# Attention and mixture-of-experts on one core: x of the last two tiles joins in PSUM, and the routing chain is put in another order

**Trace summary.** The page is one execution under the profiler, slowest core; times in us unless marked ns, Lnnn a source line. Parts: engine busy times, 40 slices in busy tenths (PEclk is TensorE's granted clock), DMA queues, the critical chain, the costliest instruction groups (busy, mean ns, idle before and its releaser), DMA issues.

```text
span 163.6 us, 2686 instructions
## 1 busy us (share of the span) xinstructions
PE 126.2 (77%) x663; PEld 89.8 (55%) x664; DVE 102.3 (63%) x280; ACT 72.6 (44%) x166; POOL 102.6 (63%) x103
## 2 busy tenths in 40 slices
PE   4379949999999997500989999999999999970000
PEld 1174614656656654400627888988889888850000
DVE  0683899799999999587974544444544445320372
ACT  2637329894654310056502554655456555550000
POOL 7853856999999999200087477777777764452000
PEclk9956996999999999655579999999999999996555
DMA  4949955164665500005123312333323351012885
GB/s 115 279 84 335 346 164 196 32 177 122 216 192 125 203 0 0 4 28 168 62 64 92 104 64 96 114 96 110 100 96 99 99 116 68 34 64 84 270 312 167
DMA packets 17752, 20.86 MB, mean 128 GB/s; under 512 B 2288, under 2 KB 16144, under 8 KB 17744
## 3 DMA queue, kind: packets, MB, share of 16 engines
q1 hardware_dynamic: 14112, 13.37, 26.7%
q0 software_dynamic: 2400, 6.56, 13.5%
q10 hardware_dynamic: 1232, 0.84, 1.7%
HBM read 15.62 MB, written 5.14 MB: 127 GB/s over the span
## 4 chain that ended last, share of the span: by engine, by line
PE 63%; DVE 14%; DMA 7%; POOL 5%; issue 4%; ACT 3%; SPq 1%; POOLq 0%
PE x_banks L1074 7%; PE x_banks L1075 7%; PE x_banks L1076 7%; PE Z L956 6%; PE Z L958 5%; PE Z L957 5%; DMA oT<-choice_rows 3%; PE Z L1074 3%; PE Z L1076 3%; PE Z L1109 3%; PE Z L1075 3%; PE x_banks L1088 3%; PE x_banks L981 3%; DVE terms L629 3%; PE x_banks L923 3%
## 5 line engine op out<-in xcount | busy, mean ns | idle before, releaser
L453 POOL DMA_INDIRECT terms<-xn_rows,src_tok x23 | 22.9, 996 | 21.4 <-DVE src_tok L632 14.7
L471 POOL DMA_INDIRECT choice_rows<-terms,dst_row x23 | 22.7, 986 | 14.5 <-ACT terms L601 9.6
L425 POOL TENSOR_TENSOR w_lo<-w_raw,w_hi 128x1536 fp32r<-128x1536 f32 x8 | 27.6, 3460 | 3.0 <-ACT w_hi L518 3.0
L629 DVE TENSOR_TENSOR terms<-Z,qx 128x640 f32<-128x640 f32 (+1 forms) x32 | 20.5, 688 | 5.0 <-PE Z L958 4.8
L304 POOL TENSOR_TENSOR kv<-kx 128x640 f32<-128x640 f32 x15 | 18.6, 1260 | 5.5 <-PE Z L958 3.3
L629 DVE TENSOR_TENSOR C<-x_banks,C 128x256 f32<-128x256 f32 x23 | 9.8, 424 | 19.0 <-ACT C L587 19.0
L1074 PE MATMUL x_banks<-w_hi,xh 128*128 x46 | 20.0, 434 | 0.0
L1076 PE MATMUL x_banks<-w_hi,xl 128*128 x46 | 18.2, 396 | 0.0
L1075 PE MATMUL x_banks<-w_lo,xh 128*128 x46 | 18.2, 395 | 0.0
L629 DVE TENSOR_TENSOR xl<-x_banks,xh 128x256 fp32r<-128x256 f32 x23 | 9.8, 424 | 13.4 <-ACT xh L581 13.4
L587 ACT ACTIVATE C<-x_banks 128x256 f32<-128x256 f32 x23 | 8.8, 384 | 19.3 <-PE x_banks L1076 19.3
(11 more groups left out here) (151 smaller groups left out, 251.9 us busy)
## 6 DMA issues: line engine op xcount, KB each, us to landing
toep<-kpad SPq DMA_DIRECT2D x16, 128.0 KB, 4.3
w_raw<-in_L_ffn_Wg SPq DMA_DIRECT2D x8, 256.0 KB, 4.2
w_raw<-in_L_ffn_Wu SPq DMA_DIRECT2D x8, 256.0 KB, 4.4
w_raw<-in_L_ffn_Wd SPq DMA_DIRECT2D x8, 256.0 KB, 4.9
xn_rows<-Q SPq DMA_DIRECT2D x4, 256.0 KB, 2.1
C<-choice_rows SPq DMA_DIRECT2D x4, 256.0 KB, 4.4
oT<-choice_rows SPq DMA_DIRECT2D x4, 256.0 KB, 5.5
C<-in_ctx SPq DMA_DIRECT2D x6, 128.0 KB, 4.4
```

Of the source, the lines that this page charges most:

```text
L425: nc.gpsimd.tensor_tensor(w_lo[:, e, :], w_raw[:, s, :], w_hi_f[:, e, :], ALU.subtract).then_inc(s_lo, 1)
L453: pool.indirect_dma_start(rows[:, k % 4, :], None, xn_d, bass.IndirectOffsetOnAxis(ap=src_tok[:, k:k + 1], axis=0)).then_inc(s_gath[k % 4] ...
L471: pool.indirect_dma_start(y_d, bass.IndirectOffsetOnAxis(ap=dst_row[:, n:n + 1], axis=0), ys[:, n % 4, :], None).then_inc(s_scat[n % 4], 16)
L629: return nc.vector.tensor_tensor(dst, a, b, op)
```

**Old kernel.**

- median of three runs: 163.89 us (163.68 to 163.95)
- the profiled execution: 165.64 us
- its span: 163.6 us, mean granted clock 0.87
- busy TensorE, VectorE, ScalarE, GpSimd: 126.2, 102.3, 72.6, 102.6 us
- chain that ended last: TensorE 63%, VectorE 14%, DMA 7%, GpSimd 5%, ScalarE 3%

**Computes.**

```python
# x, ctx: (8, 128, 256) f32
x = x + xattn(ctx, ctx, layernorm(x), ssm_kernel, D, 8)    # long convolution of products k*v, 16 heads
xn = layernorm(x)                                          # over the last axis, eps 1e-5

probs = softmax(xn @ Wr)                                   # 8 experts
topk_w, topk_idx = top_k(probs, 2)
topk_w = topk_w / sum(topk_w)
for i in range(8):
    w_i = sum(topk_w * (topk_idx == i))
    h = silu(xn @ Wg[i]) * (xn @ Wu[i])                    # 256 wide
    output += w_i * (h @ Wd[i])
return x + output
```

**Change tried.** TensorE puts a zero and then x of tiles 6 and 7 into the PSUM banks of the last pair ahead of the attention sum, which is added to them; VectorE takes the statistics from PSUM, ScalarE normalises these two tiles from PSUM and copies them to X afterwards. Four clock matmuls stand ahead of the last attention addition. VectorE uses the counts before the last pair's root has come, and ScalarE takes this root behind four normalised tiles instead of six. The slot weights are worked out earlier on VectorE and summed on TensorE in front of the first block, in another PSUM bank, and the counts of clock matmuls behind them go from 6 and 4 to 5 and 3.

```diff
-    CLOCK0, CLOCK_C, CLOCK1, CLOCK2 = 6, 4, 6, 4
+    CLOCK0, CLOCK_C, CLOCK3, CLOCK1, CLOCK2 = 6, 4, 4, 5, 3
...
-        wslot_ps = Z1[:, 1, 0:3 * NBLK].rearrange("p (n k) -> p n k", n=3)
+        wslot_ps = Z0[:, 1, 0:3 * NBLK].rearrange("p (n k) -> p n k", n=3)
...
             def normalise(n, tiles):
-                act.wait_ge(s_shift, n + 1)
+                act.wait_ge(s_shift, n)
                 for b in range(tiles.start, tiles.stop):
-                    nc.scalar.activation(Q[:, b, :], X[:, b, :], ACT.Identity, bias=shift[:, b:b + 1],
+                    new = X1_ps[3][:, b % 2, :] if b in (6, 7) else X[:, b, :]
+                    nc.scalar.activation(Q[:, b, :], new, ACT.Identity, bias=shift[:, b:b + 1],
                                          scale=rstd[1][:, b:b + 1]).then_inc(s_xn, 1)
...
             take_root(2)
-            normalise(0, slice(0, 6))
+            normalise(1, slice(0, 4))
             take_root(3)
-            normalise(1, PAIR[3])
+            normalise(1, slice(4, 6))
+            normalise(2, PAIR[3])
+            nc.scalar.copy(X[:, PAIR[3], :], X1_ps[3]).then_inc(s_kept3, 1)
...
+            def last_statistics():
+                for b in range(2):
+                    last = nc.vector.bn_stats(stats[:, 6 + b, :], X1_ps[3][:, b, :])
+                return mark(last)
...
             shifts(slice(0, 6))
-            add_x(3)
-            settle(new_statistics(3))
-            settle(aggregate(PAIR[3], 1))
-            variance(PAIR[3], 1)
-            ln_chain = reciprocal_root(PAIR[3], 1, 3)
+            ln = last_statistics()
 
             dve.wait_ge(s_rank, 1)
             count = rank_ps[:, B, :]
-            step(tt(more[:], count.unsqueeze(2).to_broadcast([P, E, T // P]), full[:], ALU.is_gt))
+            n = mark(tt(more[:], count.unsqueeze(2).to_broadcast([P, E, T // P]), full[:], ALU.is_gt))
+            settle(ln)
+            ln = aggregate(PAIR[3], 1)
+            settle(n)
             n = mark(total(nblk[:], more[:]))
+            settle(ln)
+            variance(PAIR[3], 1)
+            settle(n)
+            step(tt(prior[:], nblk[:].unsqueeze(1).to_broadcast([P, E, E]), tri[:], ALU.mult))
+            step(total(blk0[:], prior[:]))
+            ln_chain = reciprocal_root(PAIR[3], 1, 3)
             ln = next(ln_chain)
...
```

Slots, their choice and their sum follow with the Newton steps between them, then the rounding and `shifts(PAIR[3])`. Behind `src_tok`, VectorE now waits for the exponential first and places the weights' steps between those of `owner`; `w_pay` comes before `empty`, `row_f` and `dst_row`, not behind them. On TensorE:

```diff
+            def add_last_x():
+
+                pe.wait_ge(s_qlog, NG)
+                for b in range(2):
+                    nc.tensor.matmul(X1_bank[3][:, b, 0:2 * CW], ones[:], none[:, 0:1].to_broadcast([P, 2 * CW]),
+                                     start=True, stop=False)
+                    nc.tensor.matmul(X1_ps[3][:, b, :], ident[:], X[:, 6 + b, :], start=False, stop=False)
...
                         last = nc.tensor.matmul(X1_bank[g][:, b, t * CW:(t + 1) * CW], oT[:, g, 2 * t + b, :],
-                                                fw[:, t * CW:(t + 1) * CW], start=True, stop=True)
+                                                fw[:, t * CW:(t + 1) * CW], start=g < NG - 1,
+                                                stop=g < NG - 1 or t == LT - 1)
...
             ranks(slice(0, 6))
+            add_last_x()
+            pe.wait_ge(s_qkv, H - 1)
+            keep_clock(Z0[:, 0, :], CLOCK3)
             add_attention(3)
...
             pe.reg_load(expert[0], owner[0:1, 0:1])
+            pe.wait_ge(s_wpay, 1)
+            for n in range(NT):
+                last = nc.tensor.matmul(wslot_ps.rearrange("p n k -> p (n k)"), at_row[:, n, :],
+                                        w_pay[:, n].rearrange("p n k -> p (n k)"), start=n == 0, stop=n == NT - 1)
+            last.then_inc(s_wslot, 1)
             keep_clock(Z0[:, 0, :], CLOCK2)
...
-                if c == 0:
-                    slot_weights()
...
+                    if c == 2:
+                        pe.wait_ge(s_wsb, 1)
...
-                    if c == 3:
-                        pe.wait_ge(s_wsb, 1)
...
             pe.wait_ge(s_lo, E)
-            pe.wait_ge(s_kept, NG)
+            pe.wait_ge(s_kept3, 1)
             turns(pe, turn)
```

More of the change, by code:

```diff
@@ L277, in xattn_moe_kernel @@
         s_kept = sem("s_kept")
+        s_kept3 = sem("s_kept3")
         s_owner = sem("s_owner")
@@ L795, in _ @@
             shifts(slice(0, 6))
-            add_x(3)
-            settle(new_statistics(3))
-            settle(aggregate(PAIR[3], 1))
-            variance(PAIR[3], 1)
-            ln_chain = reciprocal_root(PAIR[3], 1, 3)
+            ln = last_statistics()
             dve.wait_ge(s_rank, 1)
             count = rank_ps[:, B, :]
-            step(tt(more[:], count.unsqueeze(2).to_broadcast([P, E, T // P]), full[:], ALU.is_gt))
+            n = mark(tt(more[:], count.unsqueeze(2).to_broadcast([P, E, T // P]), full[:], ALU.is_gt))
+            settle(ln)
+            ln = aggregate(PAIR[3], 1)
+            settle(n)
             n = mark(total(nblk[:], more[:]))
-            ln = next(ln_chain)
[L807 to L815, removed]
+            settle(ln)
[4 more added lines that the diff above has]
+            ln_chain = reciprocal_root(PAIR[3], 1, 3)
+            ln = next(ln_chain)
             n = mark(nc.vector.scalar_tensor_tensor(slot[:], blk0[:].unsqueeze(1).to_broadcast([P, B, E]), float(P),
@@ L823, in _ @@
             settle(ln)
-            shifts(PAIR[3])
+            ln = next(ln_chain)
             settle(n)
             n = mark(total(slot_f[:], picked[:].rearrange("p k b e -> p (k b) e")))
+            settle(ln)
+            ln = next(ln_chain)
             settle(n)
             n = mark(nc.vector.tensor_scalar(slot_blk[:], slot_f[:], 0.5 - P / 2, SNAP, ALU.add, ALU.add))
+            settle(ln)
+            shifts(PAIR[3])
             ln = mark(tt(gap[:], top[:, :, 1], top[:, :, 0], ALU.subtract))
@@ L847, in _ @@
                 total(src_tok[:], index_ps[:, 0:2, :].rearrange("p n k -> p k n")).then_inc(s_rows, 1)
[L849 to L854, removed]
@@ L855, in _ @@
-            ln = mark(nc.vector.scalar_tensor_tensor(empty[:], count_ps[:, 0, :], 0.0, spare[:], ALU.is_equal,
-                                                     ALU.mult))
-            settle(n)
+            dve.wait_ge(s_exp, 1)
+            n = mark(nc.vector.tensor_scalar(newton[:], gap[:], 1.0, None, ALU.add))
+            tok = mark(total(tok_f[:], index_ps[:, 0:2, :].rearrange("p n k -> p k n")))
+            settle(n)
+            n = mark(nc.vector.reciprocal(wk[:, 0, :], newton[:]))
@@ new lines, in _ @@
+            ow = mark(tt(blk1[:], blk0[:], nblk[:], ALU.add))
+            settle(n)
+            n = mark(tt(wk[:, 1, :], wk[:, 0, :], gap[:], ALU.mult))
+            settle(ow)
+            ow = mark(tt(past[:], iota_b[:].unsqueeze(2).to_broadcast([P, NBLK, E]),
+                         blk1[:].unsqueeze(1).to_broadcast([P, NBLK, E]), ALU.is_ge))
+            settle(n)
+            w = wk[:].rearrange("p k b -> p (k b)")
+            n = mark(nc.vector.tensor_copy(w_part[:, :, 0], w))
+            settle(ow)
@@ L858, in _ @@
+            ow = mark(total(owner_f[:], past[:]))
+            settle(n)
+            n = mark(tt(w_left[:], w, w_part[:, :, 0], ALU.subtract))
+            settle(ow)
             nc.vector.tensor_scalar(owner[:], owner_f[:], float(E - 1), None, ALU.min).then_inc(s_owner, 1)
-            n = mark(nc.vector.scalar_tensor_tensor(row_f[:], count_ps[:, 1, :], float(T), tok_f[:], ALU.mult,
-                                                    ALU.add))
-            settle(ln)
             settle(n)
-            tt(dst_row[:], empty[:], row_f[:], ALU.add).then_inc(s_rows, 1)
@@ L865, in _ @@
[L865 to L872, removed]
             step(nc.vector.tensor_copy(w_part[:, :, 1], w_left[:]))
@@ L876, in _ @@
                w_part[:].unsqueeze(3).to_broadcast([P, NT, 3, NBLK]), ALU.mult).then_inc(s_wpay, 1)
+            dve.wait_ge(s_index, 2)
+            n = mark(nc.vector.scalar_tensor_tensor(empty[:], count_ps[:, 0, :], 0.0, spare[:], ALU.is_equal,
+                                                    ALU.mult))
+            settle(tok)
+            step(nc.vector.scalar_tensor_tensor(row_f[:], count_ps[:, 1, :], float(T), tok_f[:], ALU.mult, ALU.add))
+            settle(n)
+            tt(dst_row[:], empty[:], row_f[:], ALU.add).then_inc(s_rows, 1)
             def turn(i, c):
@@ L1057, in _ @@
             pe.reg_load(expert[0], owner[0:1, 0:1])
-            keep_clock(Z0[:, 0, :], CLOCK2)
[L1060 to L1065, removed]
+            pe.wait_ge(s_wpay, 1)
[3 more added lines that the diff above has]
+            last.then_inc(s_wslot, 1)
+            keep_clock(Z0[:, 0, :], CLOCK2)
             def split_product(dst, hi, lo, w, tiles, n):
```

**Effect.** The edit saved 0.92% of the run time.

| | before | after |
|---|---|---|
| median of 20 runs | 164.44 us (163.68 to 166.66) | 163.14 us (162.12 to 164.78) |
| profiled execution | 165.64 us | 163.96 us |
| its span, mean granted clock | 163.6 us, 0.87 | 161.8 us, 0.886 |

The ratio, in which disturbed runs are left out, is 0.9908 with a 95% interval of 0.9879 to 0.9937: 1.5 us faster (0.0092 times 164.44 us), between 1.0 and 2.0 us by the interval. The forecast was 2.5 us, and 163.14 us lies above its range. The forecast started from 163.89 us, the median of three runs; over twenty runs the same kernel has 164.44 us.

A forecast was written before the change was run, and what follows sets the result against it. A serial chain through TensorE, VectorE and ScalarE between the last head and first expert block (64 to 88 us) was taken as the bound; 1.0 + 1.5 + 0.6 - 0.6 = 2.5 us gave 161.4 us, range 160.4 to 162.6 us.

The forecast's parts named there:

- the chain from the attention addition to `src_tok`: Second gain: root taken behind four tiles comes 1.0 us sooner, counts run in the wait; slots come 1.5 us sooner.
- The step that failed: First gain, last attention addition: clock matmuls and added x cut the idle time, eight matmuls reach full clock, 1.0 us saved.
- The step on the slot weights: First block: slot weights leaving the path save 0.6 us; slot and clock matmuls now ahead cost 0.6 us, cancelling it.
- the mark to beat: Before the first block: second gather at 83.3 us, against 84.0 us for the slot and clock matmuls after the payload.
- The forecast of a faster kernel: Whole kernel: chance of faster 0.94, same 0.03, slower 0.03.
- The strongest way to a slower kernel: TensorE's pause before the payload delays the clock: two blocks lose 2 us, addition stays at half clock, 164.3 us; slower 0.03.

**Why the kernel got 1.5 us faster, and not 2.5 us.**

**The main cause of the gain: the chain from the attention addition to `src_tok` is 1.4 us shorter.** From the start of the addition to `src_tok` (the tokens that the gathers read) the kernel before took 12.17 to 12.18 us in three traces with the addition at full clock, and the changed kernel 10.77 us. The forecast had 1.5 us for this: VectorE waited for a root that ScalarE took behind six tiles, and the counts stood in a row with the layer norm's statistics. That step was right in mechanism and size. With the root alone put back behind six tiles this stretch took 11.76 us, and the median rose from 163.14 to 164.16 us; so 1.0 us comes from taking the root behind four tiles. The other 0.4 us is what is left for the counts and for x being added on TensorE, by subtraction; neither was put back alone.

**The step that failed: 1.0 us for the clock of the last attention addition.** The forecast took 2.18 us for its eight matmuls from the one trace of before and 1.19 us for the same eight at full clock, and expected the clock matmuls to turn one into the other. They did run at full clock after the change, 1.19 us. But the kernel before had it as well: traced three more times unchanged, it took 1.19, 1.20 and 1.19 us there, behind the same pause of 2.70 us. In the first trace the granted clock fell to half in that pause, at 66 to 67 us; in the second it was still 1.00 at 68 us. The first trace was of an execution of 165.64 us, while the runs printed beside it took 163.68 to 163.95 us. That gap of 1.7 us stood beside the trace and was not used; the slow addition explains 1.0 us of it. Of 53 further runs of the kernel before, 47 had a mean clock of 0.899 to 0.906, as the three traces with the fast addition have, and three had the 0.87 of the first trace. How many of the other six had a slow addition is not known, since the mean is also lowered by a dip of the clock at 8 to 16 us, which the first trace has and the three others lack. The Trainium skill ("TensorE: Matmul & The Clock Gate", section "What's actually happening") says that the monitor behind the clock gate runs freely, so the point of transition differs from run to run; the traces here agree: behind the same work the clock fell at 66.5 us in the first trace and between 68.8 and 69.3 us in the three others.

**The step on the slot weights: a net of zero was forecast, and the traces show from 0.4 us lost to 0.35 us gained.** The forecast set 0.6 us saved in the first block against 0.6 us for matmuls now ahead of it, with the second gather's landing as the mark to beat (its own figures, 84.0 less 83.3 us, give 0.7 us). In the changed kernel's trace the exchange lost 0.4 us: from `src_tok` to the third pair of transposes took 8.40 us against 7.96 us. The saving was as large as read (from the first product to the third pair of transposes 1.49 us, 2.06 us in the kernel before), but what the clock matmuls pushed back was not only a transpose that waits for the second gather. Block 0's transposes moved from 4.49 to 5.47 us behind `src_tok`, and behind them stand a copy on ScalarE and a subtraction on VectorE, so the first product moved from 5.90 to 6.91 us. That is 1.0 us where 0.6 us was forecast. In three other traces with the slot matmuls in front (one without the four clock matmuls ahead of the addition, one with the root behind six tiles, one with block 0's transposes ahead of the three clock matmuls) the clock came up 2.9 to 3.6 us behind `src_tok` and not 5.5 us, the slot matmuls took 0.72 to 0.83 us and not 1.12 us, and the same stretch took 7.60 to 7.65 us, 0.35 us better than before. With the slot matmuls alone put back the median was 163.30 us, and with VectorE's old order too 163.48 us, ratios 0.9935 (0.9904 to 0.9966) and 0.9946 (0.9912 to 0.998) against 0.9908 (0.9879 to 0.9937): no difference that these runs resolve.

**The sum as it came out.** Nothing for the addition in most executions, 1.4 us for the chain, between 0.4 us lost and 0.35 us gained for the slot weights: 1.0 to 1.8 us, and 1.5 us was measured. The agreement is loose, as the parts outside this stretch differ by about 1 us from trace to trace. The forecast of a faster kernel held; its size was 1.0 us too large, by the one term that was the difference between two executions of the same code and no effect of the change. The miss of the time itself, 163.14 us against 161.4 us, has a second part: the 2.5 us were taken from 163.89 us, a median of three runs, and twenty runs gave 164.44 us. That is 0.55 us; from 163.89 us a gain of 1.5 us would have given 162.4 us. The strongest way to a slower kernel, two blocks at half clock behind the pause before the payload, did not occur: the products ran at full clock in every trace. The clock did come up late in the changed kernel's own trace and in one of the two without the four clock matmuls, 5.5 and 5.2 us behind `src_tok`, where it rose after 3.1 to 3.7 us in four traces of the kernel before; that the new pause of 0.54 us ahead of the slot matmuls caused this is not shown, as three traces with a pause of 0.54 or 0.55 us there had the early rise.

**What stays open.** Without the four clock matmuls the median was 163.93 us (ratio 0.9965, 0.9932 to 0.9997), although both of its traces had the addition at full clock, 1.19 and 1.17 us. Whether they help in executions that were not traced is not known.

**What to carry to other kernels.**

Before a term is read from a trace, compare the traced execution's own time and mean clock with the other runs: one that is 1.7 us above all runs beside it holds something that most executions don't, and a stretch at half clock is the first suspect. Look for it stretch by stretch: two thirds of what set the mean clock of this trace apart lay in another place than the term that was read. Where a change adds matmuls to hold the clock, trace the old kernel a few times and see whether the clock fell there at all. When work is put in front of the first block, follow the first block's whole path (transpose, copy, subtraction, product) and not just the data that lands last, and ask on which engine the moved work holds up another.

**What the runs showed of the hardware.**

A VectorE operation held up GpSimd's preparing of a gather. An indirect DMA that otherwise takes 0.95 us on GpSimd took 1.53 to 1.59 us when it started while the payload (1.31 us on VectorE, bf16, both operands from SBUF) was running. A gather that was already under way when the payload started kept its usual time: the first one of the changed kernel, 79.34 to 80.44 us, took 1.10 us, as with the payload in its old place, where it starts only after that gather has ended, and the payload kept its 1.31 us. Timeline of GpSimd in the changed kernel, where the payload ran from 80.18 to 81.49 us:

```profile
79.34 1.10 POOL L454 DMA_INDIRECT terms<-xn_rows,src_tok  x1 [12.34 <-DVE src_tok L636]
80.75 1.58 POOL L454 DMA_INDIRECT terms<-xn_rows,src_tok  x1 [0.30 <-issue]
82.63 0.95 POOL L454 DMA_INDIRECT terms<-xn_rows,src_tok  x1 [0.30 <-issue]
```

The gather ended 0.84 us after the payload (82.33 less 81.49 us); in the kernel before it was the third gather that was hit, and it ended 0.82 us after the payload (85.70 less 84.88 us). With the payload put back to its old place behind `dst_row` the second gather took 0.96 us again and the third 1.53 us. The Trainium skill ("SBUF — State Buffer", section "SBUF: two separate sides") says that VectorE and GpSimd share a pair of ports as an exclusive lock, also for a VectorE operation with two SBUF inputs against a GpSimd operation that reads SBUF; the longer gather agrees with that, though the traces do not show the lock itself, and the first gather and the payload, which ran across each other for 0.26 us, show no wait of either. The second gather's rows were used 0.6 us sooner with the payload out of its way (5.30 us after `src_tok` against 5.89 us), and the median did not fall (163.48 against 163.30 us).

A pause of TensorE of the same 2.70 us, behind the same work, was crossed at full clock in three executions and not in a fourth. The rise further on came between 2.9 and 5.5 us behind `src_tok` in the five traces with the slot matmuls in front.

Much of the rest of the spread from one execution to the next lies ahead of everything that the change touches. In the seven traces of the changed kernel and its variants the last attention addition began between 66.36 and 67.49 us, and this was set by 24 us: from the transposes of Q that began at 23.60 to 24.86 us to the addition it took 42.77 or 42.78 us in four of the seven, and 42.40 to 42.70 us in the other three. So a single trace's total says little about a change of 1 us, while the stretch from the addition to `src_tok`, measured from its own start, repeats within 0.02 us.
